# Constant products on TensorE in the dense stage and the woven convolutions, and the spare row stored 128 times

## The edit

A helper issues one product of constants, 384 columns wide, into bank 7, which nothing else reads in these stages. The dense stage gets two a group. A step of a woven convolution gets one or three ahead of its own work. To free bank 7, the node product `node_z` uses bank 5 alone, where it used banks 5 and 7 in turn, and TensorE and ScalarE take the second half of the node work ahead of the first. The spare row is stored 128 times, and an edge of partition p gathers the copy at `E_PAD + p`.

```diff
+BUSY = 384
-        c1 = dram("c1", (E_PAD + 1, D))
-        c2 = dram("c2", (E_PAD + 1, D))
+        c1 = dram("c1", (E_PAD + P, D))
+        c2 = dram("c2", (E_PAD + P, D))
...
-                sp.dma_start(c[E_PAD:E_PAD + 1, :], rows[0:1, k, :]).then_inc(rows_ready, 16)
+                sp.dma_start(c[E_PAD:E_PAD + P, :], rows[:, k, :]).then_inc(rows_ready, 16)
...
+            nc.gpsimd.iota(spare_i[:], pattern=[[1, 1]], base=E_PAD, channel_multiplier=1).then_inc(consts, 1)
...
             def node_relu(g):
                 need(act, nd["z1"], g.j + 1)
                 need(act, nd["u1"], g.j - 1)
-                nc.scalar.activation(v1[0:D, g.at(2), :], bank[5 + 2 * g.at(2)][0:D, :], ACT.Relu, bias=bias[:, 4:5])\
+                nc.scalar.activation(v1[0:D, g.at(2), :], bank[5][0:D, :], ACT.Relu, bias=bias[:, 4:5])\
...
-                    woven(act, k, [(rows_in, 3 if k < 2 else 0)], [(node_evac, 3), (node_relu, 4), (node_norm, 2)])
+                    woven(act, k, [(rows_in, 3 if k < 2 else 0)], [(node_relu, 4), (node_evac, 3), (node_norm, 2)])
...
+            steady = cols[:].rearrange("p k t -> p (k t)")
+
+            def keep_busy(columns):
+                nc.tensor.matmul(bank[7][:, 0:columns], before[:], steady[:, 0:columns], start=True, stop=True)
+
+            def dense_busy(g):
+                keep_busy(BUSY)
...
             def node_z(g):
                 need(pe, nd["r1"], g.j + 1)
-                need(pe, nd["g1"], g.j - 1)
-                products(bank[5 + 2 * g.at(2)][0:D, :], wu1[:, 0, :], hsT[0:D, g.at(2), :], nd["z1"])
+                need(pe, nd["g1"], g.j)
+                products(bank[5][0:D, :], wu1[:, 0, :], hsT[0:D, g.at(2), :], nd["z1"])
...
-            pipelined(pe, NG, [(out1, 1), (tr1, 0), (z1, 0)])
+            pipelined(pe, NG, [(out1, 1), (dense_busy, 0), (tr1, 0), (dense_busy, 0), (z1, 0)])
...
+                def conv_busy(g):
+                    for _ in range(1 if g.c % 3 < 2 else 3):
+                        keep_busy(BUSY)
...
                 if k < 3:
-                    woven(pe, k, stages, [(node_z, 3), (node_out, 4), (node_turn, 2)])
+                    stages = [(conv_busy, 0)] + stages
+                    woven(pe, k, stages, [(node_out, 4), (node_z, 3), (node_turn, 2)])
...
-            nc.vector.tensor_scalar(at[:, 4, :], found[:, :, 0], float(E_PAD), None, ALU.min)
+            nc.vector.tensor_scalar(at[:, 4, :], found[:, :, 0], spare_row[:, 0:1], None, ALU.min)
```

More of the change, by code:

```diff
@@ L193, in build @@
         relu_b2 = sb("relu_b2", [P, D])
+        spare_i = sb("spare_i", [P, 1], I32)
+        spare_row = sb("spare_row", [P, 1])
         st_s = sb("st_s", [P, ET], I32)
@@ L1221, in _ @@
                 nc.vector.tensor_copy(blk[:, k, :, :], blk_i[:, k, :, :]).then_inc(blk_f, 1)
-            dve.wait_ge(consts, 8)
+            dve.wait_ge(consts, 9)
+            nc.vector.tensor_copy(spare_row[:], spare_i[:])
             nc.vector.tensor_copy(iota_lo[:], iota_lo_i[:])
```

## The program it belongs to

```python
# layer 0, every node (dense) and every edge
msg  = (gelu(e_in @ mW1 + mb1) @ mW2 + mb2) * sigmoid(gelu(e_in @ gW1 + gb1) @ gW2 + gb2)
agg  = segment_sum(msg, dst)
upd  = gelu(concat([h, agg]) @ uW1 + ub1) @ uW2 + ub2
out  = layernorm(h + upd) * ln_g + ln_b
# layer 1, every node and every edge
e    = (relu(concat([h[src], h[dst]]) @ Wm1 + bm1) @ Wm2 + bm2) * drop
out  = relu(concat([h, segment_sum(e, dst)]) @ Wu1 + bu1) @ Wu2 + bu2
# layer 2
out  = segment_sum(h[src] @ W + b, dst) / in_degree
# layer 3, three times
h    = relu((segment_sum((h * norm_src)[src], dst) * norm_dst) @ W + b)
```

## The kernel as it stood

| | |
|---|---|
| time, median of 3 | 6821.34 us |
| profiled execution, its own time | 6816.94 us |
| its span | 6815.1 us |
| TensorE busy | 4880.8 us (72%) |
| VectorE busy | 4231.1 us (62%) |
| ScalarE busy | 3492.7 us (51%) |
| GpSimd busy | 3381.2 us (50%) |
| mean granted TensorE clock | 0.693 |
| moved by DMA | 677.18 MB, mean 99 GB/s |

### Profiler output for the unedited kernel

The page is one execution under the profiler, slowest core; times in us unless marked ns, Lnnn a source line. Parts: engine busy times, 40 slices in busy tenths (PEclk is TensorE's granted clock), DMA queues, the critical chain, the costliest instruction groups (busy, mean ns, idle before and its releaser), DMA issues. The chain is left out here.

```text
span 6815.1 us, 112075 instructions
## 1 busy us (share of the span) xinstructions
PE 4880.8 (72%) x20595; PEld 3298.6 (48%) x20595; DVE 4231.1 (62%) x13898; ACT 3492.7 (51%) x8824; POOL 3381.2 (50%) x3542
## 2 busy tenths in 40 slices
PE   5767888888887999979999777777767777222222
PEld 2225555555554444446666466656655655222221
DVE  5665555555556888877777688878864444222222
ACT  6984444444446999955555455545543333111110
POOL 0005444444445444434344366656655553777777
PEclk9995555555557999989999876666665555555555
DMA  0002222222223344345555477656556666433332
GB/s 15 0 0 75 73 73 73 74 73 73 73 74 83 94 95 95 88 106 143 142 140 141 129 194 187 186 139 159 154 135 123 130 127 118 69 60 68 64 71 57
DMA packets 1144575, 677.18 MB, mean 99 GB/s; under 512 B 898138, under 2 KB 1096550, under 8 KB 1144461
## 3 DMA queue, kind: packets, MB, share of 16 engines
q1 hardware_dynamic: 1031500, 526.97, 28.4%
q0 software_dynamic: 112960, 148.99, 13.3%
HBM read 445.59 MB, written 232.52 MB: 100 GB/s over the span
## 5 line engine op out<-in xcount | busy, mean ns | idle before, releaser
L717 POOL DMA_INDIRECT xs<-t,idx x1176 | 1110.1, 944 | 978.1 <-DMA idx<-at 583.3
L1182 PE MATMUL bank<-ident,msg 128*96 128x128 f32 (+1 forms) x1568 | 389.4, 397 | 921.4 <-ACT msg L985 721.7
L717 POOL DMA_INDIRECT xs<-c,idx x784 | 748.9, 955 | 519.2 <-DMA idx<-at 290.1
L1189 PE MATMUL bank<-w,aggT 96*128 96x96 f32 (+1 forms) x3136 | 679.2, 388 | 294.1 <-DVE aggT L1474 293.1
L1189 PEld LDWEIGHTS bank<-w,aggT 96*128 96x128 f32 (+1 forms) x3136 | 626.5, 296 | 375.5 <-issue 267.5
L1474 DVE TENSOR_TENSOR_SCAN aggT<-goes,aggT,bank 96x512 f32<-96x512 f16 (+1 forms) x490 | 621.2, 1268 | 263.1 <-PE bank L1135 112.0
L1182 PEld LDWEIGHTS bank<-ident,msg 128*96 128x96 f32 (+1 forms) x1568 | 275.3, 201 | 971.4 <-ACT msg L985 592.0
L717 POOL DMA_INDIRECT got<-info_d,idx x392 | 370.7, 946 | 694.8 <-DMA found<-got 590.4
L985 ACT ACTIVATE msg<-xs,now 128x96 f32<-128x96 f32 x784 | 225.4, 365 | 905.1 <-DMA xs<-c,idx 604.5
L1048 PEld LDWEIGHTS bank<-uw,u 97*128 97x128 f32 x1568 | 419.3, 327 | 479.5 <-ACT u L873 326.4
L1048 PE MATMUL bank<-uw,u 97*128 97x96 f32 x1568 | 518.0, 434 | 161.1 <-ACT u L873 161.1
(11 more groups left out here) (228 smaller groups left out, 11129.3 us busy)
## 6 DMA issues: line engine op xcount, KB each, us to landing
t<-xn SPq DMA_DIRECT2D x294, 192.0 KB, 2.3
xd<-t SPq DMA_DIRECT2D x294, 192.0 KB, 3.6
goes<-goes_d SPq DMA_DIRECT2D x392, 128.0 KB
xd<-in_x_dram SPq DMA_DIRECT2D x196, 192.0 KB, 2.4
t<-xo SPq DMA_DIRECT2D x196, 192.0 KB
hd<-t SPq DMA_DIRECT2D x196, 192.0 KB
hs<-t SPq DMA_DIRECT2D x196, 192.0 KB
out_dram<-oo SPq DMA_DIRECT2D x196, 192.0 KB
```

Source lines behind the costliest of these rows:

```text
L717: nc.gpsimd.indirect_dma_start(out=into, out_offset=None, in_=table, in_offset=bass.IndirectOffsetOnAxis(ap=indices, axis=0)).then_inc(don ...
L1182: ins = nc.tensor.transpose(bank[g.at(2)][0:m, c * P:(c + 1) * P], msg[:, g.at(2), c, 0:m], ident[:])
L1189: ins = nc.tensor.matmul(tok(bank[2 + g.at(2)], m)[:, c, :], aggT[0:m, g.at(3), c * P:(c + 1) * P], w2[:] if k == 0 else w3[:, k - 1, :], ...
```

## Measured

Run time went down by 7.9%.

| | before | after |
|---|---|---|
| time, median | 6820.94 us (4 runs, 6820.11 to 6821.72) | 6280.61 us (4 runs, 6272.14 to 6282.97) |
| ratio, 95% interval | | 0.9206 (0.919 to 0.9222) |
| span of the profiled execution | 6815.1 us | 6270.3 us |
| mean granted clock | 0.693 | 0.852 |

The account below looks back on a forecast made before the run. It took TensorE's work at half clock plus two gaps a group to bound the dense stage, and VectorE nearly the first two convolutions. Savings of 340, 60, 130 and 10 us sum to 540 us: 6280 us, between 6000 and 6620.

Parts of the forecast that it names:

- a dense group at the full clock: Dense stage: a group of 8.2 us becomes 5.7 us at the full clock, 490 us saved over 196 groups.
- the clock would hold for two thirds of it: Dense stage: the full clock was expected for some two thirds of the 490 us, so 340 us saved.
- the other ground of the forecast: Busier TensorE should raise the clock: where its share is 87% the granted clock is 0.97.
- The first two convolutions: First two woven convolutions: nearer VectorE's limit, so only 60 us saved.
- The third convolution: Third woven convolution: 98 groups of about 7.6 us can lose 1.3 us each, 130 us; the copies add 10 us.
- TensorE's own time was taken to be the chain: Third convolution: each of 98 groups of about 7.6 us can lose 1.3 us at a higher clock, 130 us.
- The copies: Third convolution: copies of the spare row spread reads of one address, DMA being 67% busy; 10 us saved.
- The strongest way to slower: Clock stays at half: dense products add 370 us, the convolutions' about 200, giving 7390 us; chance of slower 0.10.
- The 130 us of the third convolution: Third convolution: 98 groups of about 7.6 us, each able to lose 1.3 us.
- the 200 us: If the clock stays at half: the convolutions' 1.7 constant products a group add about 200 us.

## Looking back

### Why the prediction was right in sum, and where its terms were not

The change made the kernel 540 us faster, and 455 us of that is TensorE's clock in the dense stage. The kernel before had TensorE at a granted clock of 0.50 (1.2 GHz) there, 81% busy; with two constant products of 384 columns a group it is 1.00 (2.4 GHz), and a group falls from 8.2 to 5.7 us. With these products alone in the old kernel it took 6355 us for 6819. With 32 columns instead of 384 in the same places the clock stayed at 0.50 and the changed kernel took 6790 us (one run): the work raises the clock, not the number or place of the instructions. That is the mechanism that had been forecast; the sizes of its parts were not right.

- **The forecast for a dense group at the full clock was right.** It said 5.7 us, 490 us for all 196 groups; measured were 5.69 us in the timeline and 455 us for the stage, 2.3 us a group.
- **That the clock would hold for two thirds of it was wrong: 340 us forecast, 455 measured.** This discount came from a convolution where a 77% busy TensorE had a clock of 0.68. A busy share does not tell the clock, not even within one stage: in the dense stage 85% busy went with 1.00 at 384 columns and with 0.50 at 32, and 81% without products gave 0.50 where 82% with one of the two products gave 0.94. That 87% went with 0.97 elsewhere, the other ground of the forecast, was no better a guide.
- **The first two convolutions gave 38 us, forecast were 60.** The forecast put the gain down to the clock, and that step failed. The new order of the node work and the single bank alone took 9 and 19 us off them, at 0.68 and 0.69 of the clock; without the products in the convolutions the changed kernel lost only 7 and 2 us there, which is within the noise of a stage. I had not costed the order at all; alone it is worth 47 us. Which of the two does it, order or bank, stays open: they were changed together.
- **The third convolution gave 69 us, forecast were 140** with the copies. Here the step that failed is that TensorE's own time was taken to be the chain. Moving the constant products into TensorE's wait changed nothing (6273 us for 6281), while issuing two of this stage's loads one step earlier brought it from 661 to 510 us (two edits of other stages were made with it; alone they had left it at 666 and 662 us). The chain of the changed kernel ran through SyncE's queue, which waited for the node work's output before it could issue the load that VectorE's scan needed. The kernel before shows the same waits, 296 of 600 us, but the earlier loads were not tried in it. TensorE's pace still counts: without the products the stage took 701 us. Of the 69 us the order and the single bank alone gave 20 and the copies alone 19; the products gave 17 on top of the order and 40 on top of order and copies, so the parts do not add up one by one.
- **The copies were to give 10 us; alone they gave nothing in sum.** The kernel took 6814 us for 6819. They shorten the third convolution by 19 us and lengthen the fourth by 16. There GpSimd never waits for data, and its gathers rose from 968 to 1009 ns. The rows land sooner (ScalarE starts on them 1.64 us after the last gather, for 2.30), VectorE's work moves against GpSimd's, and 67 instead of 11 of 392 gathers begin just after VectorE started an operation with two inputs from SBUF, where they take 1.21 us. With the copies gathered in the third convolution only, the kernel took 6259 us and the fourth convolution 998 us for 1011.
- **The strongest way to slower did not come, but it exists.** It named a clock that stays at half. The run with 32 columns is its mild form: the stages up to the first convolution took 66 us more than before the change.

So the sum was right by luck, since errors of size cancel: 115 us too little in the dense stage against 22 and 71 us too much in the first three convolutions and 18 us of loss in the fourth that was not seen. The 130 us of the third convolution (1.3 us a group) and the 200 us that the constant products of all three convolutions were to cost at the low clock had been put down without working.

### What to carry to other kernels

Where TensorE sits at 0.50 of its clock through a whole stage and the other engines are below 60%, constant products can pay for themselves; how many columns it takes has to be tried, as the busy share does not say (32 columns twice a group did nothing here, 384 twice gave the full clock, 384 once gave 0.94 of it on average). Put them into the waits, not ahead of the chain: the same two products were worth 104 us more when both lay in a wait. Look at a stage's loads before its compute: the largest single gain beyond the change, 151 us in one stage, was one step of lead for two loads in a queue that stood waiting for the node work. A change that is neutral in sum can be a gain in one stage and a loss in the next, so split by stage before it is kept or dropped.

### What the runs showed of the hardware

- **TensorE can stay at the lower clock through a whole stage without one long wait.** In the dense stage before, its two waits a group were 0.68 and 0.93 us, it was 81% busy, and the clock record shows one stretch of 1642 us at 0.50; with two constant products of 384 columns a group the clock was 1.00. Shorter waits alone do not do it: with products of 32 columns the waits were 0.41 and 0.77 us, TensorE was 85% busy, and the clock stayed at 0.50. The Trainium skill, "TensorE: Matmul & The Clock Gate", section "Why this matters for your kernels", advises to avoid idle gaps between bursts of matmuls. In this stage that was not enough: none of these runs had a wait of TensorE above 0.93 us, and they differ by the columns that were streamed. The Trainium skill, same page, "Part 1: The HAM clock gate", gives two levels, 1.2 and 2.4 GHz. The clock record here shows only 0.50 and 1.00, and every value between is a mean over both.
- **Many reads of one DRAM row keep the DMA engines longer.** With the gathered spare row stored 128 times the DMA engines were busy 48% for 66% in the third convolution at 129 and 127 GB/s. In the fourth it was 27% for 33% at 66 GB/s, and 33% again when that convolution alone went back to the one row in tables of the same size.
- **VectorE can slow a GpSimd gather.** A gather that begins 0.05 to 0.35 us after VectorE started an operation of 128x384 with two inputs from SBUF (0.56 us) takes longer: mean 1.21 us for 0.96 in the changed kernel's last convolution (67 of 392 gathers), 1.15 us for 0.94 in its dense stage (118 of 784), where VectorE runs no scan. No other gather of these two stages took over 1.02 us, also where VectorE's scan ran beside it. The Trainium skill, "GPSIMD Engine Reference", section "1. Specifications", says that GpSimd shares its SBUF interfaces with VectorE and is disturbed by VectorE instructions with two SBUF inputs. The trace agrees, with about 0.2 us a hit.
